# Adding K's bias on DVE instead of by a product of ones on TensorE

### What does this kernel compute?

```python
def attn(x, Wq, Wk, Wv, Wo, bo, Wf, bf):
    q, k, v = x @ Wq, x @ Wk, x @ Wv             # each split into 16 heads of 64
    qf = relu(q @ Wf + bf)
    kf = relu(k @ Wf + bf)
    kv = einsum('blhf,blhd->bhfd', kf, v)
    out = einsum('blhf,bhfd->blhd', qf, kv)
    n = maximum(einsum('blhf,bhf->blh', qf, kf.sum(axis=1)), 1e-6)[..., None]
    return (out / n).reshape(b, l, d) @ Wo + bo
x = x + layernorm(attn(layernorm(x), ...))
x = x + layernorm(ffn(layernorm(x), ...))        # silu gate, two 4096x4096 with gelu, down to 1024
```

### What was edited?

K's product is 8 matmuls with no ninth. DVE adds the bias, now a float32 tile of 128 x 512 loaded from memory, while it reads the bank, and writes the sum to `kf` in bf16 (`shift_k`, signalled by the new semaphore `kb`). ACT then takes the Relu of `kf` in place. The waits for the bank go by `kb`; the product of kf and v still waits for ACT. The small bf16 bias row and its preparation are gone; some small tiles have other addresses.

```diff
@@ def project_k(g, m0):
             if i >= 4:
-                e.wait_ge(S["kfe"], g * 8 + i - 3)
+                e.wait_ge(S["kb"], g * 8 + i - 3)
...
             for ic in range(NCH):
-                e.matmul(ps[2 + i % 4][:, :],
+                m = e.matmul(ps[2 + i % 4][:, :],
                          xT_chunk(t, m0, ic)[:, sub * 128:(sub + 1) * 128],
                          t["WK"][:, ic * D + half * 512: ic * D + half * 512 + 512],
-                         start=(ic == 0), stop=False)
-            e.matmul(ps[2 + i % 4][:, :], t["ones2"][:, :], t["bfr"][:, :],
-                     start=False, stop=True).then_inc(S["km"], 1)
+                         start=(ic == 0), stop=(ic == NCH - 1))
+            m.then_inc(S["km"], 1)
@@ def project_v(g, m0):
             elif g > 0:
-                e.wait_ge(S["kfe"], g * 8 + i + 5)
+                e.wait_ge(S["kb"], g * 8 + i + 5)
@@ tensor_program, tile 0, ahead of the fold of WQ
-                e.wait_ge(S["kfe"], 8)
+                e.wait_ge(S["kb"], 8)
@@ vector_program
+    def shift_k(g, first, count):
+        for i in range(first, first + count):
+            sub, half = divmod(i, 2)
+            e.wait_ge(S["km"], g * 8 + i + 1)
+            o = sub * 1024 + half * 512
+            e.tensor_tensor(t["kf"][:, o:o + 512], ps[2 + i % 4][:, :], t["bfb"][:, :],
+                            ALU.add).then_inc(S["kb"], 1)
@@ def constants():
-        small(e.tensor_copy(t["bfr"][:, :], t["btmp"][:, 1024:1536]))
...
-        small(e.scalar_tensor_tensor(t["bfr"][:, :], t["bfr"][:, :], t["lomask"][:, 0:1],
-                                     t["btmp"][:, 1024:1536], ALU.mult, ALU.add))
@@ vector_program, the loop over tiles
             if g == 0:
                 evac_v(g)
                 evac_fold(t["WK"], 0)
+                shift_k(g, 0, 8)
                 norm_in(s, 1)
                 evac_fold(t["WQ"], 16)
             else:
+                if g != NT:
+                    shift_k(g, 0, 8)
                 if tile + 1 < NT:
                     norm_in(s, tile + 1)
                 evac_v(g)
@@ vector_program, behind the last tile of a sequence
         stats_xp(s * 16 + 14)
         shift_xp(s * 16 + 14)
+        if s + 1 < NSEQ:
+            shift_k((s + 1) * NT, 0, 2)
         stats_xp(s * 16 + 15)
         shift_xp(s * 16 + 15)
+        if s + 1 < NSEQ:
+            shift_k((s + 1) * NT, 2, 6)
@@ def evac_k(g, first, count):          (ACT)
-            e.wait_ge(S["km"], g * 8 + i + 1)
+            e.wait_ge(S["kb"], g * 8 + i + 1)
             o = sub * 1024 + half * 512
-            e.activation(t["kf"][:, o:o + 512], ps[2 + i % 4][:, :], AF.Relu,
+            e.activation(t["kf"][:, o:o + 512], t["kf"][:, o:o + 512], AF.Relu,
                          bias=0.0, scale=1.0).then_inc(S["kfe"], 1)
@@ scalar_program, the first loads
-    for name, dst in (("bor", t["btmp"][0:2, 0:1024]), ("bfr", t["btmp"][0:2, 1024:1536]),
+    for name, dst in (("bor", t["btmp"][0:2, 0:1024]), ("bfb", t["bfb"][:, :]),
```

More of the change, by code:

```diff
@@ L58, in build_program @@
                    ("wfbd", [128, 128]), ("ident", [128, 128]), ("pat", [16, 1024]),
-                   ("ones2", [128, 128]), ("bf2", [128, 1]), ("bfr", [2, 512]),
+                   ("ones2", [128, 128]), ("bf2", [128, 1]), ("bfb", [128, 512]),
                    ("bor", [2, 1024]), ("lomask", [128, 1]),
@@ L99, in build_program @@
         ("ident", [128, 128], BF16, 2048),
[L100 to L104, removed]
+        ("wfbd", [128, 128], BF16, T0 + 160 * KB),
+        ("ones2", [128, 128], BF16, 2304),
+        ("bor", [128, 1024], BF16, 2560),
+        ("ksc", [128, NCH * 224], BF16, 4608),
+        ("bfb", [128, 512], F32, 8192),
         ("WK", [128, NCH * D], BF16, 10 * KB),
@@ L1399, in _prep_inputs @@
     sh["bf2"] = asc(np.concatenate([bfv, bfv])[:, None])
-    sh["bfr"] = asc(np.broadcast_to(np.concatenate([bfv] * 8)[None, :], (2, 512)))
+    sh["bfb"] = asc(np.broadcast_to(np.concatenate([bfv] * 8)[None, :], (128, 512)))
     sh["bor"] = asc(np.broadcast_to(np.asarray(L0_attn_bo, dtype=f32)[None, :], (2, 1024)))
```

### What did one profiled run look like?

One profiled execution on the slowest core, in us unless ns is written; L12 is line 12 of the kernel. 1 busy time (PEld: TensorE's weight loads), 2 busy tenths in 40 slices (PEclk: granted clock), 3 DMA queues, 4 the chain that ended last, 5 costly groups with the idle time before them and its releaser, 6 DMA issues.

```text
span 5300.6 us, 62877 instructions; the slowest of 8 cores (5294.9 to 5300.6 us)
## 1 busy us (share of the span) xinstructions
PE 5132.3 (97%) x24240; PEld 2339.3 (44%) x24240; DVE 1321.8 (25%) x2124; ACT 1008.6 (19%) x1434; POOL 347.6 (7%) x414
## 2 busy tenths in 40 slices
PE   7979899999999999999999999999999999999996
PEld 3434444444444444444444444444444444444442
DVE  4263432221222023211311133113111241131111
ACT  2343331100001012211111022111110211111110
POOL 1040220000000011000000020000000200000001
PEclk9989999999999999999999999999999999999998
DMA  6051345998888545444444654444446444444453
GB/s 138 17 167 56 97 118 104 237 238 209 210 210 212 135 76 103 139 151 154 152 152 151 131 105 111 153 153 152 154 151 160 96 83 158 151 153 153 151 164 78
DMA packets 197691, 753.11 MB, mean 142 GB/s; under 512 B 22740, under 2 KB 22740, under 8 KB 187160
## 3 DMA queue, kind: packets, MB, share of 16 engines
q1 hardware_dynamic: 153792, 564.20, 32.5%
q0 software_dynamic: 41584, 176.41, 19.2%
q10 hardware_dynamic: 2024, 8.47, 0.4%
HBM read 766.00 MB, written 159.38 MB: 175 GB/s over the span
## 4 chain that ended last, share of the span: by engine, by line
PE 93%; DVE 3%; issue 1%; DMA 1%; POOL 1%; ACT 1%; DVEq 0%; POOLq 0%; ACTq 0%; SPq 0%
PE psb L574 44%; PE psb L539 17%; PE psb L514 8%; PE psb L507 8%; PE psb L600 8%; PE psb L305 2%; PE psb L322 2%; PE psb L335 2%; DVE st L636 1%; DVE st L637 1%; DMA WV<-wv 1%; PE psb L398 0%; DVE qf L690 0%; POOL rr L1166 0%; DVE fsb L939 0%
## 5 line engine op out<-in xcount | busy, mean ns | idle before, releaser
L574 PE MATMUL psb<-T,ring 128*128 128x512 bf16 x7680 | 1689.4, 379 | 0.0
L574 PEld LDWEIGHTS psb<-T,ring 128*128 128x128 bf16 x7680 | 751.5, 98 | 906.1
L514 PE MATMUL psb<-xnw,ring 128*128 128x512 bf16 x2048 | 485.5, 380 | 6.6 <-DVE Ra L864 6.6
L507 PE MATMUL psb<-xnw,ring 128*128 128x512 bf16 x2048 | 485.6, 380 | 1.8 <-ACT xT L971 1.7
L539 PE MATMUL psb<-Rc,big 128*128 128x512 bf16 x1024 | 383.0, 379 | 0.0
L539 PE MATMUL psb<-Ra,big 128*128 128x512 bf16 x1024 | 383.0, 379 | 0.0
L539 PE MATMUL psb<-Rb,big 128*128 128x512 bf16 x1024 | 382.9, 379 | 0.0
L539 PE MATMUL psb<-R,big 128*128 128x512 bf16 x1024 | 382.9, 379 | 0.0
L1119 ACT ACTIVATE tmp<-psb 128x512 f32<-128x512 f32 x288 | 171.9, 597 | 1071.6 <-PE psb L574 1071.6
L574 PE MATMUL psb<-Ra,ring 128*128 128x512 bf16 x1536 | 347.2, 379 | 0.0
L574 PE MATMUL psb<-Rc,ring 128*128 128x512 bf16 x1536 | 347.2, 379 | 0.0
(11 more groups left out here) (125 smaller groups left out, 3424.5 us busy)
## 6 DMA issues: line engine op xcount, KB each, us to landing
ring<-hs SPq DMA_DIRECT2D x672, 512.0 KB, 3.4
ring<-w_t POOLq DMA_DIRECT2D x192, 512.0 KB, 6.5
hs<-ring SPq DMA_DIRECT2D x160, 512.0 KB, 6.6
big<-h_t POOLq DMA_DIRECT2D x64, 1024.0 KB, 12.1
xr<-x SPq DMA_DIRECT2D x64, 512.0 KB, 5.5
hs<-big SPq DMA_DIRECT2D x64, 512.0 KB, 3.2
xp_hbm<-z SPq DMA_DIRECT2D x32, 512.0 KB, 5.3
xpr<-xp_hbm SPq DMA_DIRECT2D x32, 512.0 KB, 15.0
```

The lines of the kernel that those rows point to most:

```text
L507: m = e.matmul(ps[p][:, :], b1[:, o:o + 128], xn_win(t, w, h * 8 + ic), start=(ic == 0), stop=(ic == NCH - 1))
L514: m = e.matmul(ps[p + 1][:, :], b2[:, o:o + 128], xn_win(t, w, h * 8 + ic), start=(ic == 0), stop=(ic == NCH - 1))
L574: m = e.matmul(ps[n % 8][:, :], wb[:, ic * 128:(ic + 1) * 128], src, start=(ic == 0 and pi < 5), stop=(ic == 15), skip_group_check=(pi >= 5))
```

### What were the times without the change?

| | before |
|---|---|
| median of 3 runs | 5303.27 us (5302.67 to 5303.73) |
| the profiled execution: time | 5302.18 us |
| the profiled execution: span of the slowest core | 5300.6 us |
| PE busy | 5132.3 us (97%) |
| DVE busy | 1321.8 us (25%) |
| ACT busy | 1008.6 us (19%) |
| chain that ended last: PE | 93% |
| chain: K's matmuls L305, V's L322, Q's L335 | 2% each |
| mean granted TensorE clock, cores 0 to 7 | 0.991 to 0.993 |

### What was expected?

The prediction took TensorE to bound this stage. Its terms, 28 us V waits + 9 us tile 0 transposes + 2 us load and second sequence's first K tile - 14 us ones products, gave +25 us: 5328 us, range 5320 to 5340.

### What happened to the run time?

New time over old: 1.0092, so slower.

The changed kernel is slower. In the first comparison it took 5346.2, 5360.0 and 5365.1 us, 1.0092 of the time before (95% interval 1.0053 to 1.0130); beside it the kernel before took 5302.7 to 5303.9 us in four executions and 5339.2 us in a fifth. In a second one it took 5343.5, 5344.2 and 5345.5 us, 1.0077 (1.0060 to 1.0094), beside 5301.4 to 5305.1 us before. (In some executions of each kernel, the one before included, all four cores of a die ran at a clearly lower clock; they are left out of what follows unless named.)

The account below looks back on a forecast made before the run.

Parts of the forecast that it names:

- Bound by TensorE, and 14 us of ones products removed: K stage: TensorE is the bound; dropping 64 ones products of 0.22 us each saves 14 us, all on the chain.
- The new order on DVE makes TensorE wait: After K: normalisation follows DVE's adds, delaying V's evictions and tile 0's transposes; TensorE waits cost 28 and 9 us.
- Five waits of 5.5 us and one of nearly 10: V stages of five tiles: about 5.7 us each, 28 us; transposes behind tile 0's K: 9 us.
- The sum of +25 us: Whole kernel: 28 us V waits, 9 tile 0's transposes, 2 bias load and second sequence's first K tile, less 14.
- TensorE's clock behind the waits: After the new idle stretches: TensorE's clock may fall; given only with the range 5320 to 5340 us, no separate size.
- The way to the other side: V's evictions not behind the normalisation: only removed products and small costs left, 5291 us; chance of faster 0.03.

### Why was the prediction wrong?

**Bound by TensorE, and 14 us of ones products removed: right.** With the adds fitted between DVE's other work, six of the eight tiles got shorter by 1.4 to 1.8 us each on the core that was read, the price of eight ones products of 0.22 us. Not all of it arrives at the end: the first tile of each sequence gave back 1.5 and 4.3 us to later work on ACT.

**The new order on DVE makes TensorE wait: right, and it is the main cause.** DVE takes K's eight banks as they fill, so the next tile's normalisation of 10.9 us moves behind K, and V's first eviction behind the normalisation. Five waits of 5.5 us and one of nearly 10 were forecast as 28 and 9 us; the changed kernel has 26.9 and about 10. The proof is the kernel before with nothing changed but that DVE starts the normalisation after K: it has 27.7 and 9.4 us of the same waits and took 5355 us against 5303.6. The other way round, the changed kernel with adds and statistics alternating took 5299 us against 5344, its adds, Relus in place and load being the same.

**The sum of +25 us: right for what it counted.** With TensorE kept busy in the waits by matmuls that nobody reads, and the waits as they were, the changed kernel took 5330.9 us, 27 above the time before.

**The step that failed: TensorE's clock behind the waits, which the prediction kept out of its sum.** It named the clock only as a reason for the upper end of the range, 12 us above the forecast. Each idle stretch of about 5.5 us was followed by the lower clock: behind the first one 0.50 and 0.60 were granted in the next 6 us, and four products that need 6.9 us took 9.6. The loss behind one wait was 1.3 to 2.9 us, 9 to 11 us in five, and 1 us behind the wait in the first tile. The changed kernel took 5344.2 us and with the waits filled 5330.9, which measures the term at 13 us on the slowest core; on the median core it is 10. The other 3 us come with the three slowest of the eight cores, which also ran about 8 us longer behind the last tile, at a mean clock of 0.89 from 680 to 760 us where another had 1.00. What puts a core on that course stays open: two cores of the kernel with alternating order took it as well, without the V waits. The sum with the 13 us is +38, against +41 when the changed kernel was run again. The forecast of 5328 with a range up to 5340 missed that by 16 and 4 us, and the first comparison, with a median of 5360.0, by 32 and 20. The trace of the kernel before held the warning: in windows between 350 and 420 us its mean clock is 0.73 to 0.86, behind the long gaps of the attention's second part. The Trainium skill, "TensorE: Matmul & The Clock Gate", section "HAM oscillation — how this bites in real kernels", describes a kernel in which every wait for data is followed by matmuls at the lower clock; the trace agrees, with 0.50 behind the 5.47 us wait.

**What no step of it covered: the first comparison's further 2 to 21 us.** In its profile cores 0 and 1 stood at 0.81 from 150 to 300 us and one of them needed 5363.5 us (the 8 us behind the last tile among them), while a core of the same die with the same waits needed 5331.2. When the kernel was run again, no core of the profiled execution stood at 0.81 and the time was 5343.5 to 5345.5 us. It is a cost on top in the first comparison; that the change brings it on is not shown.

**The way to the other side: right in its mechanism.** If V's evictions did not stand behind the normalisation, 5291 us was forecast; with the order mixed they do not, and it took 5299 us, less than the gain counted: in the first tile the last Relus of K then stand ahead of ACT's copies of the transposes, which costs 1.5 us, and in the first tile of the second sequence TensorE waits 4.4 us for ACT's xn.

### What carries over to other kernels?

DVE was busy for 25% of the span, and yet it became the engine that TensorE waits for: before work is moved to it, write down its queue around the place and ask what will stand behind the new wait. Here 5.5 us of added work per tile (eight adds of 0.69) made the kernel 41 us slower when they stood ahead of the 10.9 us that were there, and no slower when they alternated with them. When TensorE gains an idle stretch that the traces show to be followed by half clock, add the slow products behind it to the sum and not to the range: here 1.3 to 2.9 us for each wait of 5.5 us.

### What was not expected of the hardware?

Matmuls whose results nobody reads, put into waits that stayed as long, took 13 us off the time.

The loss behind equal waits was not equal: 1.3 us behind one wait of 5.46 us and 2.9 behind another, in one execution.

A granted clock of 0.81, between the two levels, appeared for 150 us on two cores of a die and not on the other two. The Trainium skill, "TensorE: Matmul & The Clock Gate", section "Seeing it yourself", has a peak-current limit of 13/16 (81.2%) that takes the whole die once three cores run dense matmuls. The level agrees with the 0.81; the rest does not in these runs, as all eight cores of the kernel before were granted 1.00 from 100 to 250 us, and here two cores of four were at 0.81 while their neighbours, in the same tiles, were at 1.00.
